# A softmax's power of two, written by ScalarE instead of VectorE

## The diff under test

VectorE no longer writes the power of two's bits. ScalarE does it, with an Identity activation of the same scale and bias, in place and with an int16 output, directly ahead of its square of the same group. It starts when VectorE has read `q1` for the last time. VectorE's product takes one more wait. A constant column holds the bias.

```diff
-        b_front = Signal("b_front", 3 * 8)
+        b_front = Signal("b_front", 3 * 7)
+        b_p2 = Signal("b_p2", 3)
...
                     if t % 8 == 5:
                         for b, g in front_at(k, t):
+                            sc.wait_ge(*b_front.at(b, NF * g + B_XQ))
+                            S.activation(q1[:].bitcast(i16), q1[:], ACT.Identity, scale=-128.0, bias=p2bias[:]
+                                         ).then_inc(b_p2.sem, 1)
                             sc.wait_ge(*b_front.at(b, NF * g + B_R))
                             S.activation(ee[:], xq[:], ACT.Square, bias=cc(HB)).then_inc(b_sq.sem, 1)
...
                 ts(xq[:], q1[:], HMAGIC, cc(KX), ALU.subtract, ALU.mult).then_inc(sem, 1)
                 ve.wait_ge(*b_front.at(b, f + B_XQ))
 
-                ts(q1[:].bitcast(i16), q1[:], -128.0, (HMAGIC + 127.0) * 128.0, ALU.mult, ALU.add).then_inc(sem, 1)
-                ve.wait_ge(*b_front.at(b, f + B_P2))
                 V.tensor_tensor(xq[:], sc16[:], xq[:], ALU.add).then_inc(sem, 1)
...
                 sem = b_back.sem
+                ve.wait_ge(*b_p2.at(b, g))
                 ve.wait_ge(*b_sq.at(b, g))
                 V.scalar_tensor_tensor(ee[:], ee[:], cc(CP), q1[:].bitcast(bf16), ALU.add, ALU.mult).then_inc(sem, 1)
```

More of the change, by code:

```diff
@@ L124, in build @@
         patlow = sb("patlow", [128, 1], f32)
+        p2bias = sb("p2bias", [128, 1], f32)
         hmagic = sb("hmagic", [128, 1], f32)
@@ L322, in build @@
         A_HD, A_H, A_STAT, A_AGG, A_VAR, A_XN = range(6)
-        B_CLIP, B_HALF, B_MAX, B_NEG, B_Q1, B_XQ, B_P2, B_R = range(8)
+        B_CLIP, B_HALF, B_MAX, B_NEG, B_Q1, B_XQ, B_R = range(7)
         B_E, B_SUM, B_S4, B_RS4, B_F4, B_T6, B_PAT = range(7)
-        NF, NB = 8, 7
+        NF, NB = 7, 7
         (C_SCALE, C_BIAS, C_RND, C_CLIP, C_H2, C_STAT, C_AGG, C_VAR, C_XN, C_T, C_HI, C_LO,
@@ L998, in _ @@
             V.memset(patlow[:], -PAT_LOW)
+            V.memset(p2bias[:], (HMAGIC + 127.0) * 128.0)
             step(V.memset(lift[:], (LIMIT - 1.0) * WSCALE))
```

## The program it belongs to

```python
x_int = x_int - jnp.max(x_int, axis=-1, keepdims=True)
x_int = jnp.maximum(x_int, n * x0_int)          # n = 30
q = jnp.floor(x_int / x0_int)
r = x_int - x0_int * q                          # the residue
z = r * (r + b_int) + c_int
exp_int = jnp.maximum(jnp.floor(z * jnp.exp2(n - q)), 0.0)
exp_sum = jnp.sum(exp_int, axis=-1, keepdims=True)
ratio = jnp.round(exp_sum / jnp.maximum(exp_int, 1.0))
...                                             # a power of two from ratio
```

## Baseline

| | |
|---|---|
| median of 3 runs | 600.42 us (600.22 to 601.04) |
| profiled execution | 601.67 us, span 599.9 us |
| VectorE busy | 476.4 us (79%) |
| TensorE busy | 430.3 us (72%) |
| ScalarE busy | 341.5 us (57%) |
| GpSimd busy | 284.7 us (47%) |
| chain that ended last | VectorE 49%, TensorE 28%, issue 12%, ScalarE 6% |

### Its profile

The page is one execution under the profiler, slowest core; times in us unless marked ns, Lnnn a source line. Parts: engine busy times, 40 slices in busy tenths (PEclk is TensorE's granted clock), DMA queues, the critical chain, the costliest instruction groups (busy, mean ns, idle before and its releaser), DMA issues.

```text
span 599.9 us, 7741 instructions; the slowest of 8 cores (595.2 to 599.9 us)
## 1 busy us (share of the span) xinstructions
PE 430.3 (72%) x2460; PEld 285.0 (48%) x2460; DVE 476.4 (79%) x733; ACT 341.5 (57%) x668; POOL 284.7 (47%) x285
## 2 busy tenths in 40 slices
PE   1359144358332699996767999956889899599996
PEld 1124012124112366674444676634557577367775
DVE  4846997979998899999999799998969964655332
ACT  1048567677761697974536789754647545243431
POOL 1260893956646245546233245662362851515331
PEclk9985555555555699998868999997879999799999
DMA  4410631221300042111000431220025171016430
GB/s 137 126 42 2 196 105 53 54 53 53 91 1 0 1 108 67 54 40 41 14 1 2 106 85 55 53 40 0 1 66 100 35 100 39 1 41 140 99 59 19
DMA packets 24692, 34.21 MB, mean 57 GB/s; under 512 B 5770, under 2 KB 22090, under 8 KB 24522
## 3 DMA queue, kind: packets, MB, share of 16 engines
q1 hardware_dynamic: 23596, 33.46, 23.4%
q10 hardware_dynamic: 1056, 0.26, 0.2%
HBM read 32.42 MB, written 1.28 MB: 56 GB/s over the span
## 4 chain that ended last, share of the span: by engine, by line
DVE 49%; PE 28%; issue 12%; ACT 6%; POOL 3%; DMA 1%; DVEq 0%; SPq 0%; POOLq 0%; ACTq 0%
PE bank L614 13%; PE bank L643 9%; DVE q L1018 6%; DVE pat L1181 5%; DVE rsum L1163 4%; DVE ee L1161 4%; DVE lring L1018 3%; DVE uring L1286 3%; DVE xq L1018 2%; DVE xq L1153 2%; DVE th L1018 2%; DVE qr L1018 1%; DVE rmax L1135 1%; PE bank L676 1%; PE bank L686 1%
## 5 line engine op out<-in xcount | busy, mean ns | idle before, releaser
L643 PE MATMUL bank<-w,uring 128*128 128x192 f32 x576 | 116.7, 343 | 4.3 <-POOL uring L876 4.3
L643 PEld LDWEIGHTS bank<-w,uring 128*128 128x128 f32 x576 | 103.5, 202 | 12.5 <-POOL uring L876 5.0
L876 POOL TENSOR_TENSOR uring<-uring,lring 128x384 f32<-128x384 f32 x48 | 65.1, 1360 | 79.4 <-DVE uring L1286 43.6
L614 PE MATMUL bank<-tT,w1h 128*128 128x384 f16 x384 | 99.2, 342 | 3.1 <-ACT ai L821 3.1
L614 PE MATMUL bank<-tT,w1l 128*128 128x384 f16 x384 | 98.1, 339 | 0.0
L876 POOL TENSOR_TENSOR uring<-uring,wring 128x384 f32<-128x384 f32 x48 | 53.5, 1118 | 80.7 <-DVE uring L1286 78.3
L1018 DVE TENSOR_SCALAR lring<-lring 128x384 f32<-128x384 f32 x96 | 43.8, 456 | 49.6 <-ACT lring L785 49.6
L930 POOL TENSOR_SCALAR ee<-ee,rs 128x187 f32<-128x187 f32 x96 | 55.2, 592 | 51.3 <-DVE rs L1167 51.2
L785 ACT ACTIVATE lring<-bank,lift 128x384 f32<-128x384 f32 x96 | 55.7, 580 | 31.2 <-PE bank L614 30.2
L707 ACT ACTIVATE uring<-bank 128x384 f32<-128x384 f32 x96 | 46.8, 488 | 46.5 <-PE bank L614 46.4
L1286 DVE SCALAR_TENSOR_TENSOR uring<-uring,lring 128x384 f32<-128x384 f32 x96 | 67.5, 703 | 3.3
(11 more groups left out here) (182 smaller groups left out, 822.1 us busy)
## 6 DMA issues: line engine op xcount, KB each, us to landing
lring<-w_rows SPq DMA_DIRECT2D x96, 96.0 KB, 4.2
wring<-w_rows SPq DMA_DIRECT2D x96, 96.0 KB, 4.0
lring<-in_w SPq DMA_DIRECT2D x4, 768.0 KB, 6.1
uring<-in_w SPq DMA_DIRECT2D x4, 768.0 KB, 5.8
w<-in_w SPq DMA_DIRECT2D x1, 2304.0 KB, 10.7
x<-in_x SPq DMA_DIRECT2D x8, 192.0 KB
ee<-in_wqk SPq DMA_DIRECT2D x1, 960.0 KB, 7.6
out<-res SPq DMA_DIRECT2D x8, 96.0 KB
```

The source lines that it names most:

```text
L614: last = mm(ps[:, 0:COLS], w[:, col:col + 128], T[:, j, :], start=n == 0, stop=n == 4)
L643: last = mm(o, slot_cols(u[t3 % RING][:, :], s), w2[:, t3, :], start=False, stop=t3 == TILES - 1, skip_group_check=True)
L876: G.tensor_tensor(u[t % RING][:], u[t % RING][:], wb[slot][:], ALU.mult).then_inc(d_act.sem, 1)
```

## Timing with the edit

The kernel now needs 0.52% more time.

The changed kernel took 603.86 us (603.05 to 604.08, four runs) against 600.58 us for the kernel before on the same chip. The ratio is 1.0052, with a 95% interval of 1.0034 to 1.0069: 2 to 4 us slower. One execution among the experiments, 618.02 us for an unused activation ahead of every square, was in the chip's slower state (two cores of one die took 616 us, at granted clocks of 0.79) and is left out.

What follows compares the result with a forecast made beforehand. VectorE was taken to set the pace up to about 470 us, the experts' matmuls afterwards. Seven groups gaining 9 us and five losing 6 us made 3 us less, 597.4 us, range 590 to 604 us.

Steps and rivals of the forecast that it cites:

- VectorE's instruction lay on the path: Up to about 470 us: VectorE nearly always busy, half of the chain; twelve instructions of 1.14 us removed, 13.7 us.
- the price on ScalarE: Twelve new activations, each priced like the square of the same 2244 columns, 2.16 us: some 26 us more on ScalarE.
- the late groups lose by the product standing behind the new activation: Five groups where ScalarE comes late: product about 2.1 us later, partly caught up, 1.2 us each, 6 us on.
- 1.3 us gained in each of seven groups, 9 us in all: Seven groups where ScalarE idles for the residue: new activation runs beside VectorE's add, 1.3 us each, 9 us off.
- The way to the other side that was named: Six groups overlapping experts' tiles: 2.16 us in full, TensorE's banks held up; 13 on, 8 off, 605 us; slower 0.26.

## Looking back

### Why the prediction missed

The prediction said 597.4 us; the kernel took 603.86 us, 3.3 us slower than before (ratio 1.0052), where 3 us faster was forecast. The time lies inside the range, on the wrong side of the kernel before.

**The main cause.** The power of two was moved ahead of ScalarE's square, and VectorE's product waits for that square. Of the twelve groups, 0 to 4 (early) come before the experts' tiles and 5 to 11 (late) lie beside them. In groups 7, 8 and 10 ScalarE comes to this point late, behind the experts' evictions in its list, so nearly 2.2 us of new work go straight into VectorE's wait. Over the run VectorE's idle time before the product rose from 3.1 to 18.3 us, and 12.3 of these 15.2 us lie in the late groups (0.7 to 13.0 us). The runs put a number on it: with ScalarE doing this step in those seven groups alone the kernel was 4.4 us slower (ratio 1.0074), and in the first five groups alone 0.8 us faster (0.9986). An unused activation of the same size added ahead of the square in those seven groups cost 6.3 us (1.0105); behind the square it cost nothing (1.0001). ScalarE was not always busy while the input lay ready: in group 7 `q1` was free at 306.45 us, the activation began at 312.35, and in between ScalarE idled some 2.6 us for TensorE's banks. Whether an earlier place in ScalarE's list would have used that time was not tested.

**Right: VectorE's instruction lay on the path.** It was priced at 13.7 us of busy time in a stage that VectorE bounds. Leaving the step out altogether brought 9.6 us (ratio 0.9840).

**Right: the price on ScalarE.** It was taken from the square of the same 2244 columns, 2.16 us, and measured 2.156 us. The Trainium skill, "ScalarE: Activation LUTs", section "Rules for kernel authors", budgets about 0.3 us an activation and 0.83 ns an element, which makes 2.16 us as an estimate for 2244; the trace agrees. The same step cost VectorE between 0.74 and 2.06 us. In five of the seven late groups it was 0.74 or 0.75 us, so there the move paid 2.15 us on one engine for 0.75 us on the other.

**Right: the late groups lose by the product standing behind the new activation.** The product of one late group was forecast 2.1 us later; measured from the start of the group's quotient (VectorE's first step in it) it came 2.1 us later (9.5 against 7.4 us). Five groups were forecast to lose, 6 us in all after catching up: 0, 6, 7, 8 and 10, in which ScalarE had not waited. From quotient to product they lost 8.0 us together, group 6 nothing and group 0, which has no experts' tile beside it, 1.3 us. In the kernel's time the seven late groups cost 4.4 us.

**The step that failed: 1.3 us gained in each of seven groups, 9 us in all.** From quotient to product these seven groups (1 to 5, 9 and 11) gained 1.2 us together. The step was mis-sized in three ways.
- Which groups. The seven groups in which ScalarE had waited for the residue were all taken as free. Three of them, 5, 9 and 11, lie beside the tiles; from quotient to product they changed by +0.2, -0.1 and +0.8 us.
- ScalarE's idle time is not room at the right moment. In group 4 the activation started 0.6 us after its input was ready, since ScalarE was on other work, and the group lost 0.6 us. Group 0, early but not one of the seven, started 2.0 us late in the same way and lost 1.3 us.
- What the others gained. Group 2 was put at 2.2 us. The square did end when forecast (121.28 us), but VectorE was on the rounding of a projection until 122.1 us, so the product came 1.3 us sooner. Groups 1 and 3 gained 0.7 us each.

Over the early stage (first row maximum to the product of group 4) this made 1.3 us in the trace, and with ScalarE doing the step in the early groups alone 0.8 us of the kernel's time. The forecast 9 us would have been nearly all that there was: with the step gone from both engines in all twelve groups the kernel gained 9.6 us, and the early stage became only 4.4 us shorter (146.43 against 150.86 us).

**The way to the other side that was named** put the loss on ScalarE's 2.16 us in full in six groups beside the experts' tiles (there are seven) and on TensorE's banks, 605 us in all. Its time is near the measured one, but its first half held only in groups 7, 8 and 10, which lost 2.1 to 2.4 us each. The second does not hold: with the extra activation behind the square, which delays the same evictions, the late groups cost 0.1 us (ratio 1.0001).

The Trainium skill, "Perfetto Trace Analysis", section "Optimizing Scalar/DVE Operations", says that offloading some work to ScalarE may make sense if VectorE is saturated. By the early groups the trace agrees, barely (ratio 0.9986), and in the late groups it does not (1.0074): what decided in the late groups was the place in ScalarE's order.

### What to carry to other kernels

Before work is moved to the engine with the lower busy share, look at each stage for what that engine does just before and just after the point where the work lands, and whether the relieved engine waits for something behind it there. Here idle time was room only where it lay between the moment when the moved work's input was ready and the next result that somebody waited for. To price such a move, measure its halves: the step left out on one engine, and an unused copy added on the other, by stage.

### What was not expected of the hardware and the schedule

- Which place is the dear one for the same 2.16 us activation differs between the two stages. Ahead of the square it cost 6.3 us in the seven late groups and about 2.0 us in the five early ones (8.3 in all twelve, less 6.3); behind the square 0.1 us late and about 6.6 us early (6.7 less 0.1). Part of the last is in the trace: VectorE waited 1.40 us for a projection's eviction for which it had not waited before, and 1.9 us more for the experts' gate, and the early stage became 2.8 us longer (153.7 against 150.9 us). The rest was not traced.
- VectorE's power of two on 2244 fp16 columns took 0.74 or 0.75 us in eight groups of the kernel before and 1.82 to 2.06 us in four. In those four (on core 3) GpSimd was on an operation of two tensors when it began, as at 116.42 us, and in the eight it did nothing meanwhile, as at 348.01 us. ScalarE's took 2.154 to 2.166 us in all twelve groups. That GpSimd makes the difference was not tested.
- The cost of work on one engine depends on what is left on the other: the added activation cost 8.3 us with VectorE's own step kept, and about 13 us with it gone.
